# ScalarE's order in an edge stage: states ahead of the values' copy, three count pieces one unit later

### What does this kernel compute?

```python
def _L0_gnn_ref(x, src, dst, theta_w, theta_b, phi_w, phi_b):
    x_src = x[src]
    x_dst = x[dst]
    theta_x = (x_dst - x_src) @ theta_w.T + theta_b
    phi_x = x_src @ phi_w.T + phi_b
    e = jax.nn.relu(theta_x + phi_x)
    out = jax.ops.segment_max(e, dst, num_segments=x.shape[0])
    return jnp.where(jnp.isfinite(out), out, 0.0)

def _L1_gnn_ref(feat_in, edge_row, edge_col, edge_val, W1, b1, W2, b2, eps, offset, scale):
    msg = edge_val[:, None] * feat_in[edge_col]
    aggr = jax.ops.segment_sum(msg, edge_row, num_segments=feat_in.shape[0])
    aggr = aggr + (1.0 + eps) * feat_in
    h = jnp.maximum(aggr @ W1 + b1, 0.0) @ W2 + b2
    h = jnp.maximum(h, 0.0)
    ...

    h = jnp.maximum(_layernorm(x, axis=-1), 0.0)
    x = x + _L0_gnn_ref(h, src, dst, ...)
    h = jnp.maximum(_layernorm(x, axis=-1), 0.0)
    x = x + _L1_gnn_ref(h, src, dst, edge_weight, ...)
```

### What was edited?

Two things change in ScalarE's program, both in the first edge stage. In `sort_stage` the states are copied up to `base` rather than `base - 2` before the values' copy, which is one pair of columns more. The count's second piece moves from the end of the block's first unit to its second unit, behind the work of that unit's sort and another call of `states_upto(base)`; the third piece comes behind `base + 3` rather than `base + 2`, and the fourth behind the copy out of `side_mm` and `base + 6` rather than ahead of them behind `base + 4`.

```diff
                 last.then_inc(partner_copied, 1)
-                states_upto(base - 2)
+                states_upto(base)
                 if n:
                     act.wait_ge(vals_sorted, n)
                 act.activation(moved[:, :], vals[:, :], ACT.Copy).then_inc(vals_copied, 1)
...
                     copy_job(2 * i - 1)
                     states_upto(base + 5)
                     count_piece(0, i - 1, 0)
-                    states_upto(base + 7)
+                if part == 1:
+                    states_upto(base)
+                if 0 < i <= NB and part == 1:
                     count_piece(0, i - 1, 1)
                 if i < NB and part == 1:
-                    states_upto(base)
                     act.wait_ge(raw_ready, i + 1)
...
                 if 0 < i <= NB and part == 1:
-                    states_upto(base + 2)
+                    states_upto(base + 3)
                     count_piece(0, i - 1, 2)
-                    states_upto(base + 4)
-                    count_piece(0, i - 1, 3)
                     states_upto(base + 5)
                     act.wait_ge(folded[0], base + 3)
                     evac_job(2 * i - 1, a_sb[:, i - 1, :])
+                    states_upto(base + 6)
+                    count_piece(0, i - 1, 3)
```

### Where does the old version spend its time?

The page is one execution under the profiler, slowest core; times in us unless marked ns, Lnnn a source line. Parts: engine busy times, 40 slices in busy tenths (PEclk is TensorE's granted clock), DMA queues, the critical chain, the costliest instruction groups (busy, mean ns, idle before and its releaser), DMA issues.

```text
span 4078.8 us, 37710 instructions
## 1 busy us (share of the span) xinstructions
PE 2400.7 (59%) x9009; PEld 1712.3 (42%) x9009; DVE 3134.7 (77%) x6002; ACT 2081.5 (51%) x4439; POOL 3018.1 (74%) x3192
## 2 busy tenths in 40 slices
PE   6243544454444441000178888888888888777786
PEld 5122222222222220000156766667666667655565
DVE  6889888888888888777776766666766667676687
ACT  4566666666666665444354444444444444433335
POOL 6777777777777777777667777777777777777775
PEclk8555556665655655555589999999999999999998
DMA  8566666666666666666656666666666666666664
GB/s 257 195 202 208 213 217 210 219 218 213 213 216 216 213 215 214 211 208 212 193 190 214 213 215 217 214 214 213 214 218 214 216 215 210 217 215 215 217 208 143
DMA packets 302427, 862.29 MB, mean 211 GB/s; under 512 B 65238, under 2 KB 100221, under 8 KB 302205
## 3 DMA queue, kind: packets, MB, share of 16 engines
q0 software_dynamic: 152448, 417.04, 35.1%
q1 hardware_dynamic: 145981, 439.54, 29.9%
q10 hardware_dynamic: 3776, 3.31, 0.3%
HBM read 428.68 MB, written 430.94 MB: 211 GB/s over the span
## 4 chain that ended last, share of the span: by engine, by line
POOL 38%; issue 29%; DVE 12%; ACT 9%; PE 7%; DMA 5%; DVEq 0%; SPq 0%; ACTq 0%; POOLq 0%
POOL gring L545 29%; POOL gring L501 8%; ACT valbuf L628 3%; DVE found L1239 3%; DVE side_tp L1239 3%; ACT sring L606 2%; DVE valbuf L1205 2%; PE found L841 2%; DMA gring<-table_b,src_i 2%; DVE swap L1186 2%; DMA gring<-table_hw,keybuf 1%; PE side_mm L798 1%; POOL gring L526 1%; PE partner L798 1%; ACT partner L623 1%
## 5 line engine op out<-in xcount | busy, mean ns | idle before, releaser
L501 POOL DMA_INDIRECT gring<-table_b,src_i x1514 | 1436.4, 949 | 479.5 <-issue 417.0
L545 POOL DMA_INDIRECT gring<-table_hw,keybuf x1503 | 1421.7, 946 | 477.1 <-issue 450.2
L949 PE MATMUL side_tp<-a_sb,src_i 128*128 128x256 f32 x2940 | 790.3, 392 | 197.4 <-DVE src_i L1366 196.9
L949 PE MATMUL partner<-a_sb,src_i 128*128 128x256 f32 x2940 | 763.2, 382 | 0.0
L949 PEld LDWEIGHTS side_tp<-a_sb,src_i 128*128 128x128 f32 x2940 | 547.8, 193 | 400.8 <-DVE src_i L1366 315.9
L1337 DVE SCALAR_TENSOR_TENSOR sring<-sring,valbuf,swap 128x256 f32<-128x256 f32 x781 | 375.4, 481 | 313.8 <-issue 230.5
L841 PE MATMUL found<-listf,pick 128*128 128x512 f32 (+1 forms) x784 | 451.4, 664 | 274.0 <-ACT found L590 198.0
L949 PEld LDWEIGHTS partner<-a_sb,src_i 128*128 128x128 f32 x2940 | 565.0, 192 | 78.9
L749 ACT ACTIVATE swap<-gring,valbuf 128x256 f32<-128x256 f32 x721 | 300.8, 463 | 502.1 <-DMA gring<-table_hw,keybuf 500.5
L1366 DVE TENSOR_SCALAR src_i<-found,node_half 128x512 f32<-128x512 f32 x735 | 514.7, 744 | 0.3 <-PE found L940 0.3
L749 ACT ACTIVATE partner<-gring,valbuf 128x256 f32<-128x256 f32 x392 | 171.5, 470 | 554.7 <-DMA gring<-table_hw,keybuf 554.7
(11 more groups left out here) (190 smaller groups left out, 3704.0 us busy)
## 6 DMA issues: line engine op xcount, KB each, us to landing
states<-sring SPq DMA_DIRECT2D x780, 512.0 KB, 3.0
gring<-table_b,src_i POOLq DMA_INDIRECT x1514, 2.9
gring<-table_hw,keybuf POOLq DMA_INDIRECT x1503, 3.1
table_b<-rows_n SPq DMA_DIRECT2D x24, 256.0 KB, 4.3
table_hw<-a_sb SPq DMA_DIRECT2D x24, 256.0 KB, 2.4
out_x<-sring SPq DMA_DIRECT2D x24, 256.0 KB, 2.7
x_sb<-in_x SPq DMA_DIRECT2D x6, 896.0 KB, 13.9
gring<-states,last_i POOLq DMA_INDIRECT x98, 3.1
```

Of the source, the lines that this page charges most:

```text
L501: pool.indirect_dma_start(gring[:, SLOT_OF[k], :], None, table_b, bass.IndirectOffsetOnAxis(ap=src_i[:, k:k + 1], axis=0)).then_inc(gather ...
L545: pool.indirect_dma_start(gring[:, k % SPAN, :], None, table_hw, bass.IndirectOffsetOnAxis(ap=idx1[:, k:k + 1], axis=0)).then_inc(gathered ...
L949: last = pe.matmul(picked_row(s), onehot[(NB * r + t) % 3][:, s * P:(s + 1) * P], a_sb[:, t, :], start=(t == 0 and s % 2 == 0), stop=(t == ...
```

### How long did it take before?

| what | value |
|---|---|
| time, median of 3 runs | 4083.17 us (4082.27 to 4083.41) |
| the profiled execution: its time, its span | 4080.56 us, 4078.8 us |
| DVE (VectorE) busy | 3134.7 us, 77% |
| POOL (GpSimd) busy | 3018.1 us, 74% |
| PE (TensorE) busy | 2400.7 us, 59% |
| ACT (ScalarE) busy | 2081.5 us, 51% |
| gathers of the first edge stage (L501) | 1514, of 949 ns in the mean, from 84.6 to 1994.9 us |

### What was predicted before the run?

The prediction took GpSimd's gather issue, at most 75.8 us busy per 100, as the first edge stage's limit; sparing 12 of 14 lost us gave 4083 - 12 = 4071 us, range 4067.5 to 4079.

### What happened to the run time?

Run time stayed within half a per cent, down by 0.39%.

The kernel takes 4067.32 us (median of 6 runs, 4065.82 to 4067.68) against 4083.29 us before (6 runs, 4081.8 to 4084.96): 16.0 us less, a ratio of 0.9961 with a 95% interval of 0.9951 to 0.9971 (12 to 20 us). The profiled executions, 4065.82 and 4080.56 us, differ by 14.7 us; their spans, 4064.0 and 4078.8 us, by 14.8 us.

A forecast was written before the change was run, and what follows sets the result against it.

The forecast's parts named there:

- only the stretch up to 400 us had something to give back: First edge stage: GpSimd is held up only between 100 and 400 us, losing about 14 us, all that ScalarE's order can return.
- two kinds of wait would go: VectorE's long waits for ScalarE's state copies and short ones behind the values' copy should go, some 18 of 26.5 us.
- the term of 12 us out of 14: First edge stage, 100 to 400 us: VectorE's regained time spares GpSimd about 12 of its 14 us lost.
- The way to the other side: Closely spaced count pieces make ScalarE wait for TensorE, states' copies behind; GpSimd held up again, 4085 us; chance slower 0.04.

### Why was the prediction right in kind and short in size?

**The main cause.** The kernel became 16.0 us faster because GpSimd no longer waits for free slots of the gather ring between 100 and 400 us. VectorE frees these slots when it folds the gathered columns into the running maximum, and it was held up by ScalarE, which copies the finished states (L606); its waits for these copies fell from 27.0 to 7.1 us there. From the first to the last of the 1514 gathers of the first edge stage it took 1910.3 us before and 1896.3 us after, 14.0 us less, and GpSimd's work per 100 us went from 73.2, 71.5 and 72.0 us in the three early stretches to 75.6 in each, the figure of all later ones.

**That only the stretch up to 400 us had something to give back** was right. With the new order in the first 30 units alone (units of eight columns, up to about 400 us) the kernel took 4070.7 us, 12.1 us less than before; with it in all other units alone it took 4082.5 us, no gain (ratio 0.9991 to 1.0011), though VectorE's waits for ScalarE after 400 us fell by 55 us there. Its waits for gathers rose by 47 us instead. The reason is in VectorE's own work: after the change it is busy 97.2, 96.9 and 92.0 us of the three early stretches and 86.6 us of the next, at the same rate of gathers, so only early is there next to no time in which it could make up for a wait. With the early loss gone, the old order can still cost something later: with the new order in the first 30 units alone, the profiled execution lost 2.4 us in later units of the old order. Whether the medians show this is open: 4070.7 and 4067.3 us differ by 3.4 us, with intervals that overlap.

**That two kinds of wait would go** was right: the long ones, behind the count's second piece (`count_piece`) and the values' copy (L628), and the short ones behind the values' copy alone. VectorE's waits for ScalarE up to 400 us fell by 19.9 us, where 18 were forecast. With the states alone moved, the kernel took 4073.7 us, and long waits stayed, the longest at 3.7 us, since ScalarE stood 3.69 us for TensorE's matmul of the count's piece, which runs behind the product of the side work. With the count alone moved it took 4070.7 us.

**The step that failed is the term of 12 us out of 14**, in the sum 4083 - 12 = 4071 us, and with it the low end of 4067.5 us. VectorE was to win back 18 of 26.5 us of waits, and this was taken as enough for 12 of the 14 us that GpSimd lost. The 12 had no working; in the same share as the waits it would have been 9.5 us. What came back is the whole loss: the gathers took 14.0 us less, and none of the eleven pauses (14.0 us beyond the usual 0.3 us gap) was left. The prediction had named what decides, that VectorE falls behind by the whole ring, but did not ask how far behind it would still be. Take as the distance the time from the start of the last gather of a batch of four to the end of the fold of its column, with GpSimd's own pauses in it. In the traces of all six kernels, every such pause of GpSimd that ended with a fold came with VectorE at least 15.5 us behind. An estimate from the rows gives the same: with 16 slots the batch's slots are wanted again thirteen gathers later, 16.3 us at 1.25 us each, less the 0.8 us from a fold to the gather that it releases. Up to 400 us VectorE was up to 20.0 us behind before and is at most 13.6 us behind after, so nothing is lost.

The sum of the waits does not decide. With the count alone moved 19.1 us of short waits were left, but VectorE was at most 16.1 us behind, and 11.5 us of the gathers' 14 came back; with the states alone moved there were 15.4 us of mostly long waits, VectorE was 19.1 us behind, and 8.4 us came back.

**The rest of the miss is not explained.** The spans of the two profiled executions differ by 14.8 us: 13.8 by the start of the last gather and 1.0 behind it. The medians differ by 16.0, with an interval of 12 to 20 us. The profiled execution of the kernel before, 4080.56 us, is shorter than the six that were timed with it (4081.8 to 4084.96), so the profiles bear out 14 us, and no run tells where a further 1 to 2 us lie, if they are there; against 25 other runs of the kernel before (median 4082.85 us) the gain is 15.5 us. In the profiled executions of the six kernels the part ahead of the first gather was 84.4 to 87.8 us and the part behind the start of the last one 2082.9 to 2085.5 us, so from one execution to the next these parts vary by more than that. All 14 us give 4083 - 14 = 4069 us, and a low end 1.5 us below that had no room for this spread: that 4067.32 us falls just under it is in part chance.

**The way to the other side**, that the pieces of the count would follow each other so closely that ScalarE waits for TensorE with the states behind it, did not come to weight: ScalarE waits 13.7 us for TensorE at the count up to 400 us, against 12.5 before, but the states are copied ahead of these waits, and the longest wait of VectorE is 2.7 us.

The Trainium skill, "Perfetto Trace Analysis", section "DMA Instruction — SWDGE (GPSIMD)", says that the profile's end of a DMA which GpSimd prepares is the end of writing its descriptors, not of moving the data. The trace agrees: a gather is 946 ns of GpSimd's time, and its rows land 2.9 us after the issue in the median. So the 75.6 busy of 100 us is the rate at which GpSimd hands out gathers. That the stage runs against this rate and not against the transfer is argued from the steadiness of the 75.6 us, while the DMA engines were busy 0.62 to 0.66 of the time in the windows after the change.

### What carries over to other kernels?

Where one engine feeds a ring at a fixed rate, look for the stretches in which it falls below that rate: the work that is missing there is all that a better order behind it can give, and waits elsewhere only change their name. Then ask not how much of the consumer's waits will go but how far behind the feeding engine its worst moment still leaves it: here 13.6 us cost nothing and 16.1 us did, with the ring full at about 15.5 us, whatever the waits added up to. And when a copy waits long on an engine that runs in program order, see what that engine does first on the producing side: the count's piece was late because its matmul stood behind another product.

### What had not been expected of the hardware

GpSimd's rate is steadier than expected: 75.6 to 75.8 us of work in each of the windows of 100 us shown here in which it did not wait for slots, before and after. With it a loss of 14 us in 1900 could be read off three windows.
